# The expert stage of an attention and mixture-of-experts kernel: expert weights carried in the gathered rows, bias added ahead of the second layer, pair values loaded early, transposed rows copied by ScalarE

## The chip, the core and the metric

The kernel runs on one core of a Trainium2 chip, as one hand-ordered program per engine: TensorE (PE; its weight loads are a row of their own, PEld), VectorE (DVE), ScalarE (ACT), GpSimd (POOL) and SyncE (SP), which issues transfers. The metric is the device time of one execution in microseconds. Profiles come from one profiled execution.

## The reference

One layer over 2048 tokens of width 128 (32 sequences of 64): a retention-style cross attention with a residual, then a mixture of 8 experts, of which each token takes the one with the highest gate score.

```python
x = x + xattn(layernorm(x), ctx, ctx, ...)          # the stages before, not touched
z = layernorm(x)
scores = softmax(z @ Wg + bg)                       # 8 experts
mask = one_hot(argmax(scores), 8)                   # top 1
weight = sum(scores * mask)                         # its score
h = silu(einsum('btd,edh->bteh', z, W1) + b1)       # hidden width 512
o = einsum('bteh,ehd->bted', h, W2) + b2
x = x + sum(o * mask[..., None], axis=2) * weight
```

## The kernel before

The attention stages end near 75 us of the profiled span; the change leaves them alone. What follows is the expert stage.

**Routing.** The gate scores of all 16 tiles of 128 tokens lie token by partition. DVE finds for each token the best expert (`chosen`, `marks`), its rank of that expert and its weight (1 over the sum of exponentials), and from counts the place of each token in an order sorted by expert. Two matmuls and a chain of small DVE operations give `indices`, the token that stands at each of the 2048 sorted places. From the sorted order follow 23 **pairs** (`PAIRS`, 16 tiles and 8 experts, less 1): each pair is a tile of 128 sorted rows and one expert that has rows in it. `pair` holds for each the number 8 * tile + expert; pairs that are left over point to a block of zero weights.

**Rows.** SP writes the token rows into a table in DRAM, `token_rows`: the normalised row, the row itself (128 numbers each), and, in a last transfer after `weight_done`, `marks` (weight and rank of the chosen expert, L268 to L270). POOL then gathers the 16 sorted tiles with indirect transfers into `got_rows` (L337), after `indices_done` and all of those writes.

**The pair loop.** Each engine runs its own part for i = 0 to 22; buffers are double (`w1_now`, `hiddenT`, `y_bias`, the PSUM banks), and semaphores count.

- PE: `turn_rows(i+2)` transposes a gathered tile (L1049); `first_layer(i+1)` is 4 matmuls into a hidden bank (L1057), after slotT, the weights `w1_now` and the bank are there; `second_layer(i)` is 4 matmuls into a y bank (L1066), after the activation. Each fp32 matmul is two weight loads and two passes.
- ACT: `silu(i)`, 4 activations with the first bias (L499).
- DVE: `copy_slotT(i+2)` takes the transposed tile from PSUM (L786) and makes the tile's row of 8 weights from weight and rank (L787); `fetch_w1(i+2)` copies the expert's 128x512 first-layer weights to a fixed place (L781), after first layer i has read the buffer; `finish(i)` adds the second bias to the y bank (L794) and then weight times that onto the rows in `got_rows` (L801).
- POOL: the scatter of sorted tile t into the output (L342), after pair t + 7.

Tile and expert are known only on the chip. So each engine loads `pair[i]` into a register (`value_load`, a TENSOR_LOAD with a range check: L779 on DVE, L494 on ACT, L1052 on PE) and works out addresses from it with register instructions ahead of each operation; these are rows marked with a q (DVEq, PEldq) in the trace, and ISA or REGISTER_ALU where the order of instructions is shown. `START` = 2 is added to some semaphores at the beginning, so that waits on constants need no special first case.

Of the kernel before, what the change touches and what calls it, by code (L numbers as in the profile page):

```python
# [27 lines left out]
P = 128  # L28
# [16 lines left out]
ROW = 2 * D + 2  # L45
WEIGHT, RANK = 2 * D, 2 * D + 1
# [15 lines left out]
def build(nc, x, ctx, w_attn, g_b, out_b, w_gate, b_gate, w1, b1, w2, b2, consts, out):  # L62
    stack = ExitStack()
    with stack:
# [64 lines left out]
        marks = sb("marks", [P, TILES, 2])  # L129
# [23 lines left out]
        surplus = sb("surplus", [P, PAIRS])  # L153
        pair_f = sb("pair_f", [P, PAIRS])
        pair = sb("pair", [P, PAIRS], I32)
        row_weights = sb("row_weights", [P, 2 * P])
# [12 lines left out]
        y_bias = [sb(f"y_bias{r}", [P, D]) for r in range(2)]  # L169
# [13 lines left out]
        def const(name, *dims):  # L183
# [39 lines left out]
        hidden_done, silu_done, weighted, y_done, y_biased, out_done = map(  # L223
            sem, ("hidden_done", "silu_done", "weighted", "y_done", "y_biased", "out_done"))
# [4 lines left out]
        ring_counts = [slotT_copied, hidden_done, silu_done, y_done, y_biased]  # L229
# [5 lines left out]
        def _(sp):  # L235
# [32 lines left out]
            sp.wait_ge(weight_done, 1)  # L268
            with nc.allow_non_contiguous_dma(reason="one weight and one rank per token"):
                sp.dma_start(row_tiles[:, :, WEIGHT:ROW], marks[:, :, :]).then_inc(weights_out, 16)  # L270


        @block.gpsimd
        def _(pool):
# [65 lines left out]
            for t in range(TILES):  # L340
                pool.wait_ge(out_done, t + EXPERTS)
# [8 lines left out]
        def _(act):  # L350
# [141 lines left out]

            def silu(i, r):
                v = act.value_load(pair[0:1, bass.ds(i, 1)], min_val=0, max_val=2 * P - 1)  # L494
# [8 lines left out]

            for i in range(PAIRS):
                silu(i, i % 2)


        @block.vector
        def _(dve):
# [170 lines left out]
            def by_quarter(a):  # L680
# [10 lines left out]
            chain(nc.vector.tensor_reduce(marks[:, :, 1], rank_of_top[:, :, :], AX.X, ALU.max))  # L691
            nc.vector.tensor_tensor(chosen[:, :, :], rank_of_top[:, :, :],
                                    marks[:, :, 1:2].broadcast_to(te), ALU.is_equal).then_inc(chosen_done, 1)
# [66 lines left out]
            dve.wait_ge(dve_step, experted)  # L760
            step(nc.vector.tensor_scalar(surplus[:, :], pair_expert_f[:, :], float(EXPERTS), float(P), ALU.is_equal, ALU.mult))
# [4 lines left out]
            chain(nc.vector.tensor_scalar(pair_tile_f[:, :], pair_tile_f[:, :], float(TILES - 1), float(EXPERTS),  # L766
# [24 lines left out]
            def finish(i, r):  # L791
# [6 lines left out]
                if i >= 1:  # L798
                    dve.wait_ge(out_done, i)
# [5 lines left out]
            for i in range(2):  # L805
                fetch_w1(i, i)
            for t in range(2):
                copy_slotT(t)
# [362 lines left out]
```

## Time and profile before

| what | us |
|---|---|
| median of 3 runs | 159.93 (159.68 to 162.62) |
| the profiled execution's own time | 159.28 |
| its span in the trace | 157.2 |
| busy: PE, PEld, DVE, ACT, POOL | 126.8, 90.4, 102.3, 73.6, 61.2 |
| pair loop: first layer 0 to the last scatter's issue | 96.26 to 151.85 |

The span is what the trace covers; 2.08 us of the execution's own time lie around it. Busy times are sums over stages with different limits, so the stage of the pair loop is read by itself. A busy PE holds matmuls that overlap; its weight loads (PEld) show its pace better.

### The profile page before, as it was taken

The page shows a single profiled execution, that of the slowest core. Times are in us where ns is not written, and L with a number is a line of the kernel's source. Part 1 is how long each engine was busy: PE and PEld are TensorE (multiplying, and loading weights), DVE is VectorE, ACT ScalarE, POOL GpSimd, SP SyncE. Part 2 cuts the span into 40 slices and gives each one's busy share as a digit, 9 for nine tenths or more (in the row PEclk, how much of TensorE's full clock was granted, in tenths as well). Part 3 has the DMA queues.
Part 4 walks back from the last instruction along what each step waited for, and adds up shares of the span by engine and source line. Part 5 has one row for each costly group of instructions (what it writes and reads, how often), then busy time and mean ns, then how long its engine had stood idle before and what let it go on. Part 6 is the DMA issues. An engine that isn't in the chain of part 4 may idle for free.

```text
span 157.2 us, 3902 instructions
## 1 busy us (share of the span) xinstructions
PE 126.8 (81%) x1183; PEld 90.4 (57%) x1185; DVE 102.3 (65%) x291; ACT 73.6 (47%) x202; POOL 61.2 (39%) x78
## 2 busy tenths in 40 slices
PE   6795699999999596998841796888999988888820
PEld 2272466666666235674420333888988888788720
DVE  0478649889988796879539965466666664454320
ACT  3114955755854742258864001455445445445500
POOL 1145753985633300300000077777305433443440
PEclk9999999999999959999998558999999999999995
DMA  4999993000000000003372013333300011011010
GB/s 121 273 348 434 434 402 142 4 0 6 2 4 0 0 4 0 0 4 133 133 269 4 0 48 106 100 103 101 91 1 32 22 35 35 17 38 33 19 33 17
DMA packets 9747, 13.95 MB, mean 89 GB/s; under 512 B 3456, under 2 KB 7680, under 8 KB 9472
## 3 DMA queue, kind: packets, MB, share of 16 engines
q1 hardware_dynamic: 8160, 10.25, 18.3%
q0 software_dynamic: 1280, 3.16, 7.0%
q10 hardware_dynamic: 288, 0.30, 0.7%
q8 instruction: 10, 0.16, 0.4%
q14 instruction: 9, 0.07, 0.2%
HBM read 10.55 MB, written 3.16 MB: 87 GB/s over the span
## 4 chain that ended last, share of the span: by engine, by line
PE 45%; issue 13%; DVE 13%; POOL 11%; ACT 7%; DMA 4%; ACTq 1%; SPq 1%; DVEq 1%; POOLq 0%
PE product_banks L1066 9%; PE bank_y L1057 8%; PE score_banks L1057 8%; DMA x_all<-in_x 4%; ACT hiddenT L499 4%; PE bank_y L825 3%; DVE sim L568 3%; POOL q_sum L291 3%; PE score_banks L961 3%; POOL x_plus_b L306 3%; POOL xn L299 2%; POOL k_sum L285 2%; PE score_banks L955 2%; PE product_banks L903 2%; DVE in_lane L741 2%
## 5 line engine op out<-in xcount | busy, mean ns | idle before, releaser
L337 POOL DMA_INDIRECT got_rows<-token_rows,indices x16 | 16.4, 1025 | 30.0 <-DVE indices L753 25.4
L499 ACT ACTIVATE hiddenT<-bank_y,b_all 128x128 f32<-128x128 f32 x48 | 13.7, 368 | 26.8 <-PE bank_y L1057 26.8
L342 POOL DMA_INDIRECT out<-got_rows,indices x16 | 15.8, 984 | 25.2 <-DVE got_rows L801 25.2
L1066 PE MATMUL product_banks<-w_all,hiddenT 128*128 x184 | 24.4, 276 | 0.7 <-ACT hiddenT L499 0.7
L1066 PEld LDWEIGHTS product_banks<-w_all,hiddenT 128*128 128x128 f32 x184 | 22.4, 192 | 0.9 <-issue 0.9
L568 DVE TENSOR_TENSOR sim<-score_banks,cst 128x1024 f32<-128x1024 f32 x16 | 18.8, 1215 | 0.7 <-PE score_banks L888 0.7
L499 ACT ACTIVATE hiddenT<-score_banks,b_all 128x128 f32<-128x128 f32 x44 | 12.5, 368 | 11.7 <-PE score_banks L1057 11.7
L1057 PE MATMUL bank_y<-gateT,w_now 128*128 x96 | 13.8, 287 | 3.6 <-ACT hiddenT L499 2.1
L378 ACT ACTIVATE q_heads<-q_sum,cst 128x256 f32<-128x256 f32 x32 | 14.4, 504 | 4.8 <-POOL q_sum L291 4.8
L825 PE MATMUL bank_y<-warm 128*128 128x512 bf16 x31 | 13.1, 591 | 4.1 <-DVE slot_parts L729 2.7
L1057 PEld LDWEIGHTS bank_y<-gateT,w_now 128*128 128x128 f32 x96 | 11.6, 191 | 6.5 <-issue 6.2
L781 DVE COPY w_now<-w_all 128x512 f32 x23 | 10.2, 444 | 6.9 <-issue 3.2
L1057 PE MATMUL score_banks<-gateT,w_now 128*128 x88 | 12.7, 287 | 2.4 <-DVE w_now L781 0.8
L801 DVE SCALAR_TENSOR_TENSOR got_rows<-y_bias,row_weights,got_rows 128x128 f32 x23 | 8.1, 352 | 8.0 <-DVE y_bias L794 8.0
L794 DVE TENSOR_TENSOR y_bias<-product_banks,b_all 128x128 f32<-128x128 f32 x23 | 6.7, 291 | 10.0 <-PE product_banks L1066 9.3
L1057 PEld LDWEIGHTS score_banks<-gateT,w_now 128*128 128x128 f32 x88 | 10.6, 191 | 4.1 <-issue 3.9
L285 POOL TENSOR_TENSOR k_sum<-k_parts 128x256 f32<-128x256 f32 x8 | 5.8, 728 | 15.1 <-DVE k_parts L550 15.1
L903 PE MATMUL product_banks<-sim,values 64*32 64x256 f32 x256 | 9.2, 384 | 1.9 <-DVE sim L568 1.9
L580 DVE SCALAR_TENSOR_TENSOR ret_sum<-product_banks,cst,ret_sum 128x256 f32<-128x256 f32 x16 | 7.7, 483 | 4.7 <-ACT ret_sum L397 4.4
L888 PE MATMUL score_banks<-q_heads,k_sum 32*64 32x256 f32 x256 | 9.7, 412 | 1.4 <-ACT q_heads L378 1.4
L860 PE MATMUL bank_x<-ctxT,wat 128*128 128x256 f32 x32 | 8.7, 394 | 2.3 <-ACT xT L371 1.4
L825 PEld LDWEIGHTS bank_y<-warm 128*128 128x128 bf16 x33 | 4.1, 133 | 10.2 <-issue 5.8
(147 smaller groups left out, 214.7 us busy)
## 6 DMA issues: line engine op xcount, KB each, us to landing
w_all<-in_w SPq DMA_DIRECT2D x2, 2048.0 KB, 12.5
token_rows<-rows SPq DMA_DIRECT2D x4, 512.0 KB, 3.3
x_all<-in_x SPq DMA_DIRECT2D x4, 256.0 KB, 6.9
ctxT<-in_ctx SPq DMA_DIRECT2D x4, 256.0 KB, 7.6
cst<-in_consts SPq DMA_DIRECT2D x1, 748.0 KB, 6.4
b_all<-in_b SPq DMA_DIRECT2D x1, 512.0 KB, 17.1
wat<-in_w_attn SPq DMA_DIRECT2D x1, 448.0 KB, 4.9
cst<-in_consts ACTq DMA_DIRECT2D x1, 290.5 KB, 4.0
```

What stands on the lines that cost most here:

```text
L285: pool.tensor_tensor(k_sum[m % 2][:, :], k_parts[:, 0, :], k_parts[:, 1, :], ALU.add).then_inc(k_summed, 1)
L337: pool.indirect_dma_start(out=got_rows[:, t, :], out_offset=None, in_=token_rows[:, :], in_offset=bass.IndirectOffsetOnAxis(ap=indices[:, ...
L342: pool.indirect_dma_start(out=out[:, :], out_offset=bass.IndirectOffsetOnAxis(ap=indices[:, t:t + 1], axis=0), in_=got_rows[:, t, D:2 * D] ...
L378: last = nc.scalar.activation(q_heads[m % 2][:, g, :], q_sum[m % 2][:, :], ACT.Copy, scale=head_mask[:, g:g + 1])
L499: last = nc.scalar.activation(hiddenT[r][:, c, :], h_bank[:, P * c:P * c + P], ACT.Silu, bias=b1_all[:, bass.ds((v & (EXPERTS - 1)) * HC + ...
L568: nc.vector.tensor_tensor(sim[j][:, :, :].rearrange("p r (g i) -> p r g i", i=SEQ), score_banks[:, :, UNIT * j:UNIT * j + UNIT].rearrange( ...
L781: nc.vector.tensor_copy(w1_now[r][:, :], w1_all[:, bass.ds((v & (EXPERTS - 1)) * HIDDEN, HIDDEN)]).then_inc(w1_copied, 1)
L825: mm(bank_y[:, :], warm[:, 0:P], warm[:, :], start=True, stop=True)
L888: last = mm(score_banks[SEQ * b:SEQ * b + SEQ, r, UNIT * j:UNIT * j + UNIT], k_sum[m % 2][rows_of, keys], q_heads[m % 2][rows_of, :, queries],
L903: last = mm(out_of, values[m % 2][keys, j, Q * r:Q * r + Q], sim[j][keys, r, :], start=True, stop=True)
L1057: last = mm(hidden_banks[r][:, P * c:P * c + P], w1_now[r][:, P * c:P * c + P], slotT[:, bass.ds(((v >> 3) & (TILES - 1)) * P, P)], start= ...
L1066: last = mm(y_banks[r][:, 0:D], hiddenT[r][:, c, :], w2_all[:, bass.ds(((v & (EXPERTS - 1)) * HC + c) * D, D)], start=(c == 0), stop=(c == ...
```

## The change

A row of the table in DRAM grows from 258 to 265 numbers: instead of weight and rank it carries the weights of all 8 experts (the chosen one's, zeros for the others) and a ninth that is always zero. DVE makes these before the table is written (one memset and one product more in the routing), and `weight_done` counts to 2. The 16 instructions of L787, the zero block `row_weights` and three steps of the pair arithmetic go; `pair` becomes 16 * tile + expert, where expert 8 means a left-over pair and picks the zero.

In the pair loop, DVE no longer copies the transposed tiles; ACT does, two before `silu(0)` and one after each of the first 14 `silu(i)`. `finish(i)` becomes two multiply-adds on the gathered row: `add_b2(i)` adds weight * b2 before the second layer's result is waited for, and `add_y(i)` adds weight * y from PSUM. The buffers `y_bias` go, and the y bank's reader is now `add_y` (`out_done`, which gets the START offset). `load_pair` on DVE stands three pairs ahead, between `add_b2(i)` and `add_y(i)`; on PE two pairs ahead, between first layer i+1 and second layer i.

```diff
-ROW = 2 * D + 2
-WEIGHT, RANK = 2 * D, 2 * D + 1
+ROW = 2 * D + EXPERTS + 1
+PACK = 2 * EXPERTS
...
-            sp.wait_ge(weight_done, 1)
-            with nc.allow_non_contiguous_dma(reason="one weight and one rank per token"):
-                sp.dma_start(row_tiles[:, :, WEIGHT:ROW], marks[:, :, :]).then_inc(weights_out, 16)
+            sp.wait_ge(weight_done, 2)
+            with nc.allow_non_contiguous_dma(reason="a few weights per token"):
+                sp.dma_start(row_tiles[:, :, 2 * D:ROW], expert_weights[:, :, :]).then_inc(weights_out, 16)
...
+            def copy_slotT(t):
+                act.wait_ge(slotT_done, t + 1)
+                nc.scalar.activation(slotT[:, P * t:P * t + P], slot_banks[t % 2][:, 0:P], ACT.Copy).then_inc(slotT_copied, 1)
+
...
+            for t in range(2):
+                copy_slotT(t)
             for i in range(PAIRS):
                 silu(i, i % 2)
+                if i + 2 < TILES:
+                    copy_slotT(i + 2)
...
-            nc.vector.reciprocal(marks[:, :, 0], power_sum[:, :]).then_inc(weight_done, 1)
+            chain(nc.vector.reciprocal(top_weight[:, :], power_sum[:, :]))
+            nc.vector.memset(expert_weights[:, :, EXPERTS:EXPERTS + 1], 0.0).then_inc(weight_done, 1)
+            nc.vector.tensor_tensor(expert_weights[:, :, 0:EXPERTS], chosen[:, :, :],
+                                    top_weight[:, :].unsqueeze(2).broadcast_to(te), ALU.mult).then_inc(weight_done, 1)
...
+            def load_pair(i):
+                v = dve.value_load(pair[0:1, bass.ds(i, 1)], min_val=0, max_val=PACK * (TILES - 1) + EXPERTS)
+                experts[i] = dve.snap(v & (EXPERTS - 1))
+                tile = (v >> 4).with_bounds(max_val=TILES - 1)
+                tiles_at[i] = dve.snap(tile * ROW)
+                weights_at[i] = dve.snap(tile * ROW + (v & (PACK - 1)).with_bounds(max_val=EXPERTS))
...
+            def add_b2(i):
+                dve.wait_ge(out_done, START + i)
+                row = got_flat[:, bass.ds(tiles_at[i] + D, D)]
+                nc.vector.scalar_tensor_tensor(out=row, in0=b2_all[:, bass.ds(experts[i] * D, D)],
+                                               scalar=got_flat[:, bass.ds(weights_at[i] + 2 * D, 1)], in1=row,
+                                               op0=ALU.mult, op1=ALU.add).then_inc(b2_added, 1)
+
+            def add_y(i, r):
+                dve.wait_ge(b2_added, i + 1)
                 dve.wait_ge(y_done, START + i + 1)
...
             for i in range(PAIRS):
-                if i + 2 < TILES:
-                    copy_slotT(i + 2)
                 if i + 2 < PAIRS:
                     fetch_w1(i + 2, i % 2)
-                finish(i, i % 2)
+                add_b2(i)
+                if i + 3 < PAIRS:
+                    load_pair(i + 3)
+                add_y(i, i % 2)
...
             def second_layer(i, r):
-                v = pair_values.pop(i)
                 pe.wait_ge(silu_done, START + i + 1)
-                pe.wait_ge(y_biased, START + i - 1)
+                pe.wait_ge(out_done, START + i - 1)
...
                 if i + 1 < PAIRS:
                     first_layer(i + 1, 1 - i % 2)
+                if i + 2 < PAIRS:
+                    load_pair(i + 2)
                 second_layer(i, i % 2)
```

On DVE, in the pair loop, from the result of one pair to the next weights that are fetched, there stands before (L801 is the second half of `finish`, L786 and L787 are `copy_slotT`, L779 the register load, L781 `fetch_w1`):

```order
L801 REGISTER_ALU [waits out_done,weighted,y_biased]
L801 REGISTER_ALU
L801 ISA
L801 SCALAR_TENSOR_TENSOR got_rows<-y_bias,row_weights,got_rows 128x128
L786 COPY gateT<-score_banks 128x128 [waits slotT_done]
L787 TENSOR_SCALAR row_weights<-cst,got_rows 128x8
L779 TENSOR_LOAD pair
L779 ISA x2
L781 REGISTER_ALU [waits hidden_done]
L781 ISA
L781 COPY w_now<-w_all 128x512
```

and now, over one whole pass (L808 is `add_y`, L794 `fetch_w1`, L800 `add_b2`, L786 the register load):

```order
L808 SCALAR_TENSOR_TENSOR got_rows<-product_banks,got_rows 128x128 [waits y_done,b2_added]
L794 REGISTER_ALU [waits hidden_done]
L794 ISA
L794 COPY w_now<-w_all 128x512
L800 ISA [waits out_done]
L800 ISA
L800 REGISTER_ALU
L800 ISA
L800 SCALAR_TENSOR_TENSOR got_rows<-b_all,got_rows 128x128
L786 TENSOR_LOAD pair
L786 ISA x2
L808 SCALAR_TENSOR_TENSOR got_rows<-product_banks,got_rows 128x128 [waits y_done,b2_added]
```

The fetch now stands right behind `add_y`, with two register instructions ahead of it; copies, weights and load are gone from between them, and the load and `add_b2` stand ahead of the wait for `y_done`.

On PE, in the pair loop, from a transpose to the first matmul of a second layer, there stands before (L1049 transpose, L1052 register load, L1057 first layer, L1066 second layer):

```order
L1049 MATMUL score_banks<-cst,got_rows 128x128 [waits slotT_copied,got3]
L1052 TENSOR_LOAD pair
L1052 ISA x2
L1057 REGISTER_ALU [waits silu_done,w1_copied,slotT_copied]
L1057 REGISTER_ALU
L1057 ISA
L1057 MATMUL bank_y<-gateT,w_now 128x128 x4
L1066 REGISTER_ALU [waits y_biased,silu_done]
L1066 ISA
L1066 MATMUL product_banks<-w_all,hiddenT 128x128
```

and now (L1055 transpose, L1069 first layer, L1060 register load, L1077 second layer):

```order
L1055 MATMUL score_banks<-cst,got_rows 128x128 [waits slotT_copied,got3]
L1069 ISA [waits silu_done,w1_copied,slotT_copied]
L1069 MATMUL bank_y<-gateT,w_now 128x128 x4
L1060 TENSOR_LOAD pair
L1060 ISA x2
L1077 REGISTER_ALU [waits out_done,silu_done]
L1077 ISA
L1077 MATMUL product_banks<-w_all,hiddenT 128x128
```

The load and its check moved from ahead of the first layer to ahead of the second, and the first layer has one register instruction behind its waits instead of three.

On DVE, in the routing, from the reduction for the chosen rank to the scan of the counts (L703 before, L712 now), there stands before:

```order
L691 TENSOR_REDUCE marks<-rank_of_top 128x16 [waits dve_step]
L692 TENSOR_TENSOR chosen<-rank_of_top,marks 128x128 [waits dve_step]
L695 TENSOR_REDUCE power_sum<-powers 128x16 [waits powers_done]
L696 RECIPROCAL marks<-power_sum 128x16 [waits dve_step]
L703 SCALAR_TENSOR_TENSOR counts_to<-cst,score_banks 128x128 [waits ranks_done,chosen_done]
```

and now:

```order
L697 TENSOR_REDUCE best_rank<-rank_of_top 128x16 [waits dve_step]
L698 TENSOR_TENSOR chosen<-rank_of_top,best_rank 128x128 [waits dve_step]
L701 TENSOR_REDUCE power_sum<-powers 128x16 [waits powers_done]
L702 RECIPROCAL top_weight<-power_sum 128x16 [waits dve_step]
L703 MEMSET expert_weights 128x16 [waits dve_step]
L704 TENSOR_TENSOR expert_weights<-chosen,top_weight 128x16x8
L712 SCALAR_TENSOR_TENSOR counts_to<-cst,score_banks 128x128 [waits ranks_done,chosen_done]
```

A memset and a product stand between the reciprocal and the scan, and `weight_done` comes after them.

## Rows read from the trace of the kernel before

**Rows 1.** The page, part 2: granted TensorE clock, 40 slices of 3.93 us.
```profile
PEclk9999999999999959999998558999999999999995
```

**Rows 2.** Busy time by stretch (start:end length, then each engine, PEclk, DMA).
```profile
100.83:130.95 30.12, 27.33 (x220) 24.94 (x220) 19.41 (x65) 14.81 (x52) 14.50 (x15) 1.00 0.20 57
130.95:146.55 15.60, 14.16 (x112) 13.03 (x112) 7.19 (x20) 7.63 (x28) 6.87 (x7) 1.00 0.09 27
```

**Rows 3.** Timeline, 110.89 to 114.6 us: start, length, engine, line [idle before].
```profile
110.89 0.97 PEld L1066 LDWEIGHTS product_banks<-w_all,hiddenT 128*128 128x128 f32 x8
...
112.20 0.29 DVE L794 TENSOR_TENSOR y_bias<-product_banks,b_all 128x128 f32<-128x128 f32 x1 [0.49 <-PE product_banks L1066]
112.83 0.35 DVE L801 SCALAR_TENSOR_TENSOR got_rows<-y_bias,row_weights,got_rows 128x128 f32 x1 [0.34 <-DVE y_bias L794]
...
113.09 0.28 DVE L786 COPY gateT<-score_banks 128x128 f32<-128x128 f32 x1
...
113.30 0.28 DVE L787 TENSOR_SCALAR row_weights<-cst,got_rows 128x8 f32<-128x8 f32 x1
...
113.74 0.43 DVE L781 COPY w_now<-w_all 128x512 f32 x1 [0.17 <-issue]
...
114.57 0.19 PEld L1057 LDWEIGHTS bank_y<-gateT,w_now 128*128 128x128 f32 x1 [0.54 <-issue]
```

**Rows 4.** Timeline at 132.05 us: the same copy where no slot copy precedes it.
```profile
132.05 0.43 DVE L781 COPY w_now<-w_all 128x512 f32 x1 [0.49 <-issue]
```

**Rows 5.** One line's instructions, 112 to 114 us: DVE's register work of L779.
```profile
L779 DVEq TENSOR_LOAD <-pair x1: 315/315/315, 112.9 to 112.9; - x1
L779 DVEq FUSED_REGOPS  x1: 190/190/190, 113.3 to 113.3; - x1
```

**Rows 6.** One line's instructions, 102 to 150 us: PE's register work of L1052, L1057.
```profile
L1052 PEldq TENSOR_LOAD <-pair x20: 297/299/312, 101.7 to 145.2; - x20
L1052 PEldq FUSED_REGOPS  x20: 151/151/151, 102.1 to 145.6; - x20
...
L1057 PEldq ALU_OP  x40: 36/36/41, 102.5 to 146.3; - x40
```

**Rows 7.** Timeline, 107.3 to 109.3 us: a stretch of PE without a gap.
```profile
107.38 0.97 PEld L1057 LDWEIGHTS score_banks<-gateT,w_now 128*128 128x128 f32 x8
...
108.27 0.97 PEld L1066 LDWEIGHTS product_banks<-w_all,hiddenT 128*128 128x128 f32 x8
...
109.16 0.14 PEld L1049 LDWEIGHTS score_banks<-cst,got_rows 128*128 128x128 f32 x1
```

**Rows 8.** Timeline, 83 to 98 us: the way into the expert stage.
```profile
83.67 0.25 DVE L696 RECIPROCAL marks<-power_sum 128x16 f32<-128x16 f32 x1
...
84.06 0.42 DVE L703 TENSOR_TENSOR_SCAN counts_to<-cst,score_banks 128x128 f32<-128x128 f32 x1
...
90.84 1.22 POOL L337 DMA_INDIRECT got_rows<-token_rows,indices  x1 [25.43 <-DVE indices L753]
```

**Rows 9.** Timeline, 146.5 to 152 us: the last pair and its scatter.
```profile
146.55 0.97 PEld L1057 LDWEIGHTS bank_y<-gateT,w_now 128*128 128x128 f32 x8 [0.29 <-issue]
...
149.28 0.97 PEld L1066 LDWEIGHTS product_banks<-w_all,hiddenT 128*128 128x128 f32 x8 [0.87 <-issue]
...
150.59 0.29 DVE L794 TENSOR_TENSOR y_bias<-product_banks,b_all 128x128 f32<-128x128 f32 x1 [0.86 <-PE product_banks L1066]
...
151.85 0.98 POOL L342 DMA_INDIRECT out<-got_rows,indices  x1 [0.86 <-DVE got_rows L801]
```

**Rows 10.** Costliest groups by form (count, then busy us, mean ns, idle before).
```profile
L580 DVE SCALAR_TENSOR_TENSOR ret_sum<-product_banks,cst,ret_sum 128x256 f32<-128x256 f32 x16 | 7.7, 483 | 4.7 <-ACT ret_sum L397 4.4
...
L452 ACT ACTIVATE retT<-score_banks 128x512 f32<-128x512 f32 x2 | 1.2, 588 | 0.7 <-PE score_banks L973 0.7
...
L649 DVE COPY retT<-product_banks 128x512 f32<-128x512 f32 x1 | 0.7, 691 | 1.2 <-PE product_banks L973 1.2
```

**Rows 11.** DMA issues (KB each, us to landing).
```profile
token_rows<-marks SPq DMA_DIRECT2D x1, 16.0 KB, 3.9
```

More of the change, by code:

```diff
@@ L765, in _ @@
             chain(nc.vector.tensor_tensor(pair_tile_f[:, :], pair_lead[:, :], const("iota")[:, 0:PAIRS], ALU.add))
-            chain(nc.vector.tensor_scalar(pair_tile_f[:, :], pair_tile_f[:, :], float(TILES - 1), float(EXPERTS),
+            chain(nc.vector.tensor_scalar(pair_tile_f[:, :], pair_tile_f[:, :], float(TILES - 1), float(PACK),
                                           ALU.min, ALU.mult))
-            chain(nc.vector.scalar_tensor_tensor(out=pair_f[:, :], in0=pair_expert_f[:, :], scalar=float(last),
-                                                 in1=pair_tile_f[:, :], op0=ALU.min, op1=ALU.add))
@@ L770, in _ @@
-            nc.vector.tensor_tensor(pair[:, :], pair_f[:, :], surplus[:, :], ALU.add).then_inc(pairs_known, 1)
+            dve.wait_ge(dve_step, experted)
+            nc.vector.tensor_tensor(pair[:, :], pair_expert_f[:, :], pair_tile_f[:, :], ALU.add).then_inc(pairs_known, 1)
             dve.wait_ge(expert_w_in, 64)
             dve.wait_ge(pairs_known, 1)
-            pair_values = {}
+            got_flat = got_rows[:, :, :].rearrange("p t r -> p (t r)")
+            experts, tiles_at, weights_at = {}, {}, {}
@@ L791, in finish @@
-            def finish(i, r):
-                v = pair_values.pop(i)
-                dve.wait_ge(y_done, START + i + 1)
-                nc.vector.tensor_tensor(y_bias[r][:, :], y_banks[r][:, 0:D],
-                                        b2_all[:, bass.ds((v & (EXPERTS - 1)) * D, D)], ALU.add).then_inc(y_biased, 1)
-                dve.wait_ge(y_biased, START + i + 1)
-                dve.wait_ge(weighted, 1 + min(i + 1, TILES))
-                if i >= 1:
-                    dve.wait_ge(out_done, i)
-                row = got_rows[:, bass.ds((v >> 3) & (TILES - 1), 1), D:2 * D].rearrange("p a d -> p (a d)")
-                nc.vector.scalar_tensor_tensor(out=row, in0=y_bias[r][:, :], scalar=row_weights[:, bass.ds(v, 1)], in1=row,
+            def add_b2(i):
[4 more added lines that the diff above has]
+                                               op0=ALU.mult, op1=ALU.add).then_inc(b2_added, 1)
@@ L802, in finish @@
+            def add_y(i, r):
+                dve.wait_ge(b2_added, i + 1)
+                dve.wait_ge(y_done, START + i + 1)
+                row = got_flat[:, bass.ds(tiles_at[i] + D, D)]
+                nc.vector.scalar_tensor_tensor(out=row, in0=y_banks[r][:, 0:D],
+                                               scalar=got_flat[:, bass.ds(weights_at[i] + 2 * D, 1)], in1=row,
                                                op0=ALU.mult, op1=ALU.add).then_inc(out_done, 1)
-            nc.vector.memset(row_weights[:, P:2 * P], 0.0).then_inc(weighted, 1)
```

51 lines of the change are left out of this document (22 added, 29 removed).

## Prediction

> **What bounds the kernel now.** I read the granted clock first: the pair loop (96.26 to 151.85 us) runs at full clock, 2.4 GHz, and the only low stretch near it lies in the routing ahead of it [rows 1]. Then the busy time by stretch, which gives the pace. The first stretch runs from first layer 2 to first layer 15 and holds 13 pairs with a transpose (13 x 17 weight loads, 220 of the 221 recorded): 30.12 / 13 = 2.32 us a pair. The second, first layer 15 to 22, holds 7 pairs without: 15.60 / 7 = 2.23 [rows 2]. PE alone would be faster. Where it meets no gap, a second layer's weight loads start 0.89 us after those of the first layer, the transpose's 0.89 after that, and that one takes 0.14 [rows 7]: 1.92 us a pair with a transpose, 1.78 without. So 0.4 us a pair is a wait.
>
> The timeline shows for what. Follow one result: second layer 5 starts loading at 110.89, `y_bias` starts 1.31 later, the multiply-add on the rows 0.63 after that, the slot copy 0.26, the row weights 0.21, the fetch of weights 0.44, and first layer 8 starts 0.83 after the fetch began (0.43 for the copy, 0.40 until PE loads) [rows 3]. That is 3.68 us, and 0.89 later comes second layer 7, where it begins again: 4.57 us for two pairs, 2.29 a pair, which is the pace of rows 2. The loop is bound by DVE's order: the fetch for first layer i+3 stands behind the finish of pair i. Without copies it stands there still, 0.49 us of idle in front of it while the pair value is loaded [rows 4].
>
> **The change, part by part.** *DVE's chain.* Now `add_y` comes straight from PSUM and the fetch right behind it. I leave 1.31 from the weight loads to `add_y`, as for `y_bias`. From a multiply-add to the next queued DVE operation it is 0.26 (L801 to L786 [rows 3]), then 0.43 for the copy. Of the 0.40 until PE starts, two of three register instructions fall away, 0.04 each by their length [rows 6], more with the gaps between them: I take 0.30. Sum 1.31 + 0.26 + 0.43 + 0.30 = 2.30, with 0.89 it is 3.19 for two pairs, 1.60 a pair. This is below PE's 1.92 and 1.78, so the wait goes and PE is late next.
>
> *ACT's loop.* First layer, activation, second layer on the same buffer takes 2.73 us where nothing else is in its way (146.55 to 149.28 [rows 9]); with the second layer's 0.89 and a transpose's 0.14 two pairs need 3.76, so 1.88 a pair, and 1.81 without the transpose. With transposes PE's 1.92 decides, without them ACT's 1.81. The copy that ACT gains stands behind `silu(i)` and is needed a whole pair later; it costs nothing while ACT has room for it, and its 14.81 us of work for 13 pairs [rows 2], 1.14 a pair, leave 0.78 at PE's pace. If that cover were gone, it would cost its own length, at most the 0.59 of a copy four times as wide [rows 10].
>
> A rule speaks against this move. Here a 128x512 copy from PSUM took 0.588 us on ACT and 0.691 on DVE [rows 10], so ACT is the cheaper by 0.10. The Trainium skill's page "ScalarE: Activation LUTs" (Rules for kernel authors) says to use VectorE, not ScalarE, for simple operations, as the faster per element. [...] For this shape the measurement differs and decides; I take 0.
>
> *DVE's own pass.* It must fit into 1.8 us. Engine work: copy 0.43, `add_b2` 0.35 like L801 [rows 3], `add_y` between that and the 0.48 of a multiply-add from PSUM twice as wide [rows 10], nearer to the first: 1.14. Register work: from the load's start to the fetch it was 0.84 (112.9 to 113.74 [rows 3, 5]), and `add_b2` has four instructions of its own, between 0.04 and 0.19 each [rows 5, 6], 0.16 to 0.76: 1.0 to 1.6 in all. The register work runs beside the engine: the load started at 112.9, ahead of the slot copy and row weights that stand before it in the program [rows 3, 5], and the fetch had 0.17 of idle in front of it with three operations to hide behind, 0.49 with one [rows 3, 4]. In the new order `add_b2` and the weight copy cover it. So I take the larger of the two sums, and DVE isn't the bound; fully exposed they would add up to 2.1 to 2.9.
>
> *PE's load.* 0.30 and a check of 0.15 [rows 6] now stand in front of the second layer. While they run, PE has the first layer's 0.89 queued. I take 0; without that cover it would be 0.45 or more a pair.
>
> *The routing* gets a product over 128x128, 0.29 like `y_bias` [rows 3], and a small memset, between nothing and the same again, ahead of the scan; 0.14 us of idle stands there (83.92 to 84.06 [rows 8]). The scan leads to the indices and these to the first gather, so it is on the path: 0.15 to 0.45 us, taken as 0.25. The table's last write has the same 2048 pieces, 36 bytes each instead of 8. It landed in 3.9 us [rows 11], near 88 us, and the first gather starts at 90.84 [rows 8], so there are 2.7 us to spare; I take 0. Gathered rows are 265 numbers instead of 258 long, and the three steps of pair arithmetic that go lay beside the gather: 0.
>
> *The loop's start.* `silu(0)` stands behind a second slot copy (at most 0.59 late), but first layer 2 no longer waits for a fetch behind two copies and two row weights (about 1 us of DVE work). Between -0.5 and +0.6, taken as 0.
>
> *The end.* The last scatter starts 1.26 after `y_bias` [rows 9]; one operation with its gap, 0.63 [rows 3], falls out.
>
> *Sum.* 13 x (2.32 - 1.92) = 5.2, 7 x (2.23 - 1.81) = 2.9, plus 0.63, less 0.25: 8.5 us. Two loops within 0.04 of each other are not met exactly in every pair, so I give back 0.03 on each of 20 pairs: 7.9. From the profiled execution's 159.28 that leaves 151.4; the median of the runs lies 0.65 above that execution, and I say **151.5 us**.
>
> **The rivals.**
>
> *The load isn't early.* The order of instructions shows that only the load and its check moved; the address arithmetic still stands behind each wait. If DVE's pass is too long for its place, the load's 0.84 comes back into the chain: 2.30 + 0.84 + 0.89 = 4.03, 2.02 a pair, or up to 2.2 if PE's 0.45 shows too. For it: the four new register instructions, of which no row gives a length. Against it: the overlap in rows 3 to 5. At 2.15 the gain is 13 x 0.17 + 7 x 0.08 + 0.4 = 3.2, so 156; at 2.02, 153.5.
>
> *DVE becomes the bound (slower).* Engine and register work of a pass one after the other, at the middle of the exposed sums, 2.6 us a pair: 20 x (2.6 - 2.29) = 6.2 lost, 0.4 gained elsewhere, 165. It turns slower than before from 2.31 a pair. Against it: register work would have to wait for each engine operation, and rows 3 and 5 show a load that did not.
>
> *The gather starts late.* If the 36-byte pieces took 4.5 times the 3.9 us, 17.5, the gather would begin some 11 us late, and from 14.5 us on the gain is gone; if half of the 3.9 is fixed, 10.7 us, it begins 4.1 late, 155.6. Against it: the number of pieces is the same. The Trainium skill's page "DMA: Bandwidth & Descriptors" (Specifications) gives 512 bytes as the least transfer for full rate, with read-modify-write below; both sizes are below, so by it the price stays. No run yet shows it.
>
> *The clock.* The return to 2.4 GHz comes just at the loop's start [rows 1]. If the shifted routing put it off by one slice of 3.93 us at half speed, the loop would lose 1.9: 153.4.
>
> **How the numbers follow.** Forecast 0.72, the load not early 0.12, DVE the bound 0.05, a late gather 0.05, the clock 0.06. The range 149.5 to 155.5 runs from the sum without give-back and with the best start (8.5 + 0.5, the 0.65 not added, 150.3), less 0.8 for a routing and transposes that may cost less than taken, up to the better half of the first rival, and leaves out about 2 in 10. Two per cent, about what a measurement of this kernel can tell from no change, is 3.2 us, a time of 156.7: faster 0.90, within it 0.05 (the first rival's worst), slower 0.05.
>
> **What would show it.** First layers about 1.92 us apart with transposes and 1.81 without; PE's weight loads without gaps; the fetch some 0.26 behind `add_y` and over 0.5 ahead of its first layer; ACT's copy right behind the activations; the scan about 0.25 later; one multiply-add between the last second layer and the last scatter. It is wrong if `add_y` starts long after its second layer, with the load in front of it, if PE's gaps move from the first to the second layer, or if the first gather waits for the weights' write.

## The result and the profile after

The changed kernel took **149.52 us** (median of 4 runs, 148.98 to 150.75) against 159.93 (median of 3 runs of the kernel before beside them, 159.68 to 160.99): ratio 0.934, 95% interval 0.925 to 0.944, so faster. Here and below, runs over 1.5% longer than the fastest of their kernel are left out of medians and ratios; here it is one of before, 162.62. The profiled execution took 150.75 us with a span of 149.0 and is the slowest of its four, while the one of before (159.28, span 157.2) lies below all the runs of before. The two traces differ by 8.2 us of span, the medians by 10.4.

The pair loop now runs at PE's own pace where it transposes, and 0.02 us a pair above it where it doesn't. These are its busy times by stretch, for the same two stretches as [rows 2] (start:end length, then PE, PEld, DVE, ACT, POOL busy, PEclk, DMA):

```profile
101.71:126.26 24.55, 24.55 (x223) 24.55 (x221) 13.82 (x39) 16.45 (x63) 14.88 (x15) 1.00 0.27 72
126.26:138.95 12.69, 12.69 (x114) 12.69 (x113) 7.25 (x21) 8.05 (x29) 6.82 (x8) 1.00 0.12 38
```

That is 24.55 / 13 = 1.89 us a pair with a transpose and 12.69 / 7 = 1.81 without. PEld is busy for the whole length of both, where it had gaps before (a weight load's record is 0.19 long and the next starts 0.11 after it, so a gap under 0.08 doesn't show in this sum). Without transposes such a gap is there: first layers come 1.79 and 1.83 us apart in turn, because every other second layer starts 0.05 late. One such second layer starts at 127.21, 0.17 after the weight load ahead of it, and the activation that it waits for ended at 126.98: this is ACT's loop, as the prediction had it. One pair in the timeline of the changed kernel (start, length, engine, line, [idle before]) answers to [rows 3]:

```profile
113.99 0.97 PEld L1077 LDWEIGHTS product_banks<-w_all,hiddenT 128*128 128x128 f32 x8
114.21 0.35 DVE L800 SCALAR_TENSOR_TENSOR got_rows<-b_all,got_rows  x1 [0.16 <-issue]
...
114.88 0.14 PEld L1055 LDWEIGHTS score_banks<-cst,got_rows 128*128 128x128 f32 x1
115.00 0.97 PEld L1069 LDWEIGHTS score_banks<-gateT,w_now 128*128 128x128 f32 x8
115.27 0.35 DVE L808 SCALAR_TENSOR_TENSOR got_rows<-product_banks,got_rows 128x128 f32 x1 [0.70 <-PE product_banks L1077]
115.48 0.29 ACT L493 ACTIVATE gateT<-score_banks 128x128 f32<-128x128 f32 x1
115.53 0.42 DVE L794 COPY w_now<-w_all 128x512 f32 x1
115.89 0.97 PEld L1077 LDWEIGHTS product_banks<-w_all,hiddenT 128*128 128x128 f32 x8
...
116.89 0.97 PEld L1069 LDWEIGHTS bank_y<-gateT,w_now 128*128 128x128 f32 x8
```

Second layer at 113.99, `add_y` 1.28 later, the fetch 0.26 after that, done at 115.95, and its first layer at 116.89: the weights lie ready for 0.94 us. `add_y` itself waits 0.70 for PE. DVE has room on both sides, and PE's weight loads follow one another without a gap, eight in 0.89 us.

In the routing (answering to [rows 8]) the product and the memset stand ahead of the scan:

```profile
85.28 0.25 DVE L702 RECIPROCAL top_weight<-power_sum 128x16 f32<-128x16 f32 x1
85.59 0.27 DVE L704 TENSOR_TENSOR expert_weights<-chosen,top_weight 128x128 f32<-128x128 bf16 x1
85.62 0.07 DVE L703 MEMSET expert_weights<- 128x16 f32 x1
85.78 0.41 DVE L712 TENSOR_TENSOR_SCAN counts_to<-cst,score_banks 128x128 f32<-128x128 f32 x1
...
92.56 1.22 POOL L335 DMA_INDIRECT got_rows<-token_rows,indices  x1 [26.64 <-DVE indices L762]
```

From reciprocal to scan it is 0.50 us against 0.39. Scan to first gather is 6.78 as before, and the gather waits for `indices`, not for the weights' write, which lands in time though it takes a little longer (DMA issues, KB and us to landing, against [rows 11]):

```profile
token_rows<-expert_weights SPq DMA_DIRECT2D x1, 72.0 KB, 5.0
```

At the end of the loop (answering to [rows 9]) one operation is gone between the last second layer and the last scatter, 0.62 us from `add_y` to the scatter instead of 1.26 from `y_bias`:

```profile
141.69 0.97 PEld L1077 LDWEIGHTS product_banks<-w_all,hiddenT 128*128 128x128 f32 x8 [0.86 <-issue]
...
142.96 0.35 DVE L808 SCALAR_TENSOR_TENSOR got_rows<-product_banks,got_rows 128x128 f32 x1 [0.65 <-PE product_banks L1077]
143.58 0.98 POOL L340 DMA_INDIRECT out<-got_rows,indices  x1 [0.85 <-DVE got_rows L808]
```

**Where the 8.2 us of span came from.** 13 x (2.317 - 1.888) = 5.58 and 7 x (2.229 - 1.813) = 2.91 from the pace, 0.64 at the end, less 0.11 in the routing. First gather to first layer 0 took 4.45 instead of 5.42 us, +0.97; first layer 0 to first layer 2 took 4.70 instead of 4.57, -0.13. This makes 9.86. The missing 1.6 us lie ahead of the routing, in code that the change leaves alone: the transpose of the logits starts at 82.77 instead of 81.16. The windows show what differs there. Before first, changed second, the stretch in which the granted clock is lowest in the later attention stage:

```profile
56.00:60.00 4.00, 3.49 (x52) 0.98 (x44) 3.96 (x5) 1.13 (x3) 0.00 (x0) 0.72 0.00 0
```

```profile
60.00:64.00 4.00, 3.27 (x9) 2.64 (x10) 2.10 (x4) 0.93 (x5) 0.00 (x0) 0.64 0.00 0
```

Before, the low stretch fell where DVE is the busy engine (3.96 of 4.00) and PE's weight loads take 0.98; after, it fell where PE's weight loads take 2.64 and DVE 2.10. It moves from one execution to the next. Two experiments bear out its price: with no such stretch there (bias behind the second layer, below) the first gather came at 90.79, as before (90.84), and with one at 60.9 to 64.3 us (only the copies moved) at 92.41, as in the changed kernel (92.56).

The +0.97 ahead of first layer 0 isn't the change's alone either. Half clock lasted until 4.96 us after the first gather before and until 2.64 us after it here. In the experiment with the bias behind the second layer the loop starts as in the changed kernel, and half clock lasted until 4.5 us after the gather. From first gather to first layer 2 it took as long as before (before, changed, bias behind; the third number from the right is the granted clock):

```profile
90.84:100.83 9.99, 8.24 (x39) 4.66 (x38) 5.26 (x22) 2.28 (x8) 7.85 (x8) 0.75 0.32 85
```

```profile
92.56:101.71 9.15, 7.54 (x38) 4.52 (x37) 3.23 (x13) 2.90 (x11) 7.31 (x7) 0.85 0.32 88
```

```profile
90.79:100.74 9.95, 8.17 (x38) 4.69 (x37) 2.88 (x12) 2.90 (x11) 7.82 (x8) 0.77 0.31 84
```

So what can be put down to the change is 5.58 + 2.91 + 0.64 - 0.11 = 9.0 us and what the loop's start gives, which depends on the clock: nothing in that comparison, 0.84 in this one. The same pair of kernels measured once more (last experiment) gave 159.61, the median of 6 runs, and 150.31: 9.3 us.

Since the clock differs so from one execution to the next, the experiments are compared first by their pace in the pair loop, which ran at full clock in the stretches used, and then by their times.

### The profile page after: what moved, and what is told of

Read it like the earlier page. It is cut to its first block, busy times and chain, and to the rows that moved or that the text cites. A ratio compares the mean times of both kernels' runs of the same rounds, so it can differ in the third digit from the quotient of the medians.

```text
span 149.0 us, 3839 instructions
## 1 busy us (share of the span) xinstructions
PE 121.9 (82%) x1183; PEld 90.1 (61%) x1185; DVE 94.8 (64%) x258; ACT 76.6 (51%) x218; POOL 61.3 (41%) x78
## 4 chain that ended last, share of the span: by engine, by line
PE 46%; DVE 15%; POOL 12%; issue 12%; ACT 5%; DMA 4%; DVEq 1%; SPq 1%; ACTq 1%; POOLq 0%
PE product_banks L1077 14%; PE bank_y L1069 7%; PE score_banks L1069 6%; DMA x_all<-in_x 4%; POOL q_sum L289 3%; DVE sim L574 3%; PE score_banks L969 3%; POOL x_plus_b L304 3%; POOL xn L297 3%; PE score_banks L963 2%; POOL k_sum L283 2%; PE product_banks L911 2%; PE score_banks L954 2%; PE bank_y L954 2%; DVE in_lane L750 2%
## 5 line engine op out<-in xcount | busy, mean ns | idle before, releaser
L1077 PE MATMUL product_banks<-w_all,hiddenT 128*128 x184 | 24.7, 277 | 1.5 <-ACT hiddenT L501 1.5
L1077 PEld LDWEIGHTS product_banks<-w_all,hiddenT 128*128 128x128 f32 x184 | 22.3, 191 | 1.8 <-issue 1.8
L808 DVE SCALAR_TENSOR_TENSOR got_rows<-product_banks,got_rows 128x128 f32 x23 | 8.1, 351 | 16.6 <-PE product_banks L1077 16.6
L833 PE MATMUL bank_y<-warm 128*128 128x512 bf16 x31 | 12.2, 560 | 4.2 <-DVE slot_parts L738 2.7
L1069 PE MATMUL bank_y<-gateT,w_now 128*128 x96 | 12.8, 276 | 0.6 <-DVE w_now L794 0.6
L1069 PEld LDWEIGHTS bank_y<-gateT,w_now 128*128 128x128 f32 x96 | 11.7, 192 | 0.8 <-issue 0.8
L1069 PE MATMUL score_banks<-gateT,w_now 128*128 x88 | 11.7, 276 | 0.2 <-ACT gateT L493 0.2
L794 DVE COPY w_now<-w_all 128x512 f32 x23 | 9.9, 431 | 3.1 <-issue 1.7
L800 DVE SCALAR_TENSOR_TENSOR got_rows<-b_all,got_rows x23 | 8.2, 355 | 4.7 <-issue 3.6
L493 ACT ACTIVATE gateT<-score_banks 128x128 f32<-128x128 f32 x16 | 4.7, 292 | 12.4 <-PE score_banks L1055 12.4
L1069 PEld LDWEIGHTS score_banks<-gateT,w_now 128*128 128x128 f32 x88 | 10.7, 192 | 0.4 <-issue 0.4
L310 POOL TENSOR_TENSOR ret_gate<-retT,gateT 128x512 f32<-128x512 f32 x4 | 5.1, 1279 | 13.0 <-DVE retT L586 13.0
```

The source lines that it names most:

```text
L794: nc.vector.tensor_copy(w1_now[r][:, :], w1_all[:, bass.ds(experts[i] * HIDDEN, HIDDEN)]).then_inc(w1_copied, 1)
L833: mm(bank_y[:, :], warm[:, 0:P], warm[:, :], start=True, stop=True)
L1069: last = mm(hidden_banks[r][:, P * c:P * c + P], w1_now[r][:, P * c:P * c + P], slotT[:, bass.ds(tiles_at[i], P)], start=True, stop=True)
L1077: last = mm(y_banks[r][:, 0:D], hiddenT[r][:, c, :], w2_all[:, bass.ds(experts[i] * (HC * D) + c * D, D)], start=(c == 0), stop=(c == HC - 1))
```

## The experiments

The theory was the prediction's: DVE's chain for two pairs (3.19 us after the change) has a budget, PE's 3.78 with transposes and ACT's 3.62 without, and whatever keeps the chain below it costs nothing. Its rival was that some one part carries the gain. "Pace" stands for first layer 2 to 15 (13 pairs with a transpose) and 15 to 22 (7 without): 2.32 / 2.23 before, 1.89 / 1.81 after.

### One part undone

**Slot copies back on DVE** (ahead of the fetch; ACT only does its activations):

```diff
-                nc.scalar.activation(slotT[:, P * t:P * t + P], slot_banks[t % 2][:, 0:P], ACT.Copy).then_inc(slotT_copied, 1)
+                nc.vector.tensor_copy(slotT[:, P * t:P * t + P], slot_banks[t % 2][:, 0:P]).then_inc(slotT_copied, 1)
```

> The changed kernel with the slot copies back on DVE, ahead of the fetch. Theory (a budget): DVE's chain for two pairs, 3.19 us by the prediction, only has to stay under PE's 3.78 (13 pairs with a transpose, 1.89 each as measured after the change) and ACT's 3.62 (7 pairs without). The copy adds 0.28: 3.47, still under both. Pace stays 1.89 and 1.81; the loop's start may gain up to 0.9 because the first activation no longer stands behind the second copy; time 148.8 to 149.7. Rival (the move to ACT is what pays): half of 0.28 comes back in each of 13 pairs, 1.8 us, 151.3.

Measured: pace 1.89 / 1.81, 148.81 us, ratio 0.931 (0.924 to 0.938). The move to ACT is not what pays in the loop. The start of the loop differs as expected. In the changed kernel `silu(0)` stands behind the second slot copy on ACT:

```profile
96.55 0.28 ACT L493 ACTIVATE gateT<-score_banks 128x128 f32<-128x128 f32 x1 [10.61 <-PE score_banks L1055]
...
98.31 0.28 ACT L493 ACTIVATE gateT<-score_banks 128x128 f32<-128x128 f32 x1 [1.49 <-PE score_banks L1055]
...
99.33 1.14 ACT L501 ACTIVATE hiddenT<-bank_y,b_all 128x128 f32<-128x128 f32 x4 [0.73 <-issue]
```

It starts 2.32 us after first layer 0 (97.01), and 0.73 of that is its own register load, which comes only after the copy. With the copies on DVE it starts 1.38 after it, and first layer 2 comes 3.78 after first layer 0 instead of 4.70:

```profile
96.30 0.97 PEld L1069 LDWEIGHTS bank_y<-gateT,w_now 128*128 128x128 f32 x8 [1.41 <-issue]
...
97.60 0.49 DVE L786 COPY gateT<-score_banks 128x128 f32<-128x128 f32 x2 [1.49 <-PE score_banks L1055]
97.68 1.14 ACT L497 ACTIVATE hiddenT<-bank_y,b_all 128x128 f32<-128x128 f32 x4 [13.07 <-PE bank_y L1069]
```

**Second bias behind the second layer again** (`y_bias`, then one multiply-add):

```diff
+                nc.vector.tensor_tensor(y_bias[r][:, :], y_banks[r][:, 0:D],
+                                        b2_all[:, bass.ds(experts[i] * D, D)], ALU.add).then_inc(b2_added, 1)
```

> The changed kernel with the second bias added behind the second layer again (y + b2, then one multiply-add on the row). Theory (budget): 3.19 + 0.63 = 3.82 us for two pairs, 1.91 a pair in both stretches, against 1.89 and 1.81: 13 x 0.02 + 7 x 0.10 + 0.64 at the end = 1.6 us lost, 151.1. Rival (this part carries the gain): half of 0.63 in each of 20 pairs and 0.64 at the end, 6.9 us lost, 156.4.

Measured: pace 1.97 / 1.96, 152.62 us, ratio 0.955 (0.949 to 0.962). Near the budget's figure, 0.06 a pair above it (why, isn't shown); far from the rival's.

**DVE's load in front of its fetch again:**

```diff
                 if i + 2 < PAIRS:
+                    load_pair(i + 2)
                     fetch_w1(i + 2, i % 2)
                 add_b2(i)
-                if i + 3 < PAIRS:
-                    load_pair(i + 3)
                 add_y(i, i % 2)
```

> The changed kernel with DVE's pair load back in front of its fetch, behind add_y. Theory (budget): the fetch follows add_y's start after 0.84 instead of 0.26, 3.19 + 0.58 = 3.77 us for two pairs, 1.89 a pair: nothing lost with transposes, 7 x 0.08 = 0.5 without, 150.0. Rival (the early load carries the gain, as in the prediction's first rival): 4.03 for two pairs, 2.02 a pair, 3.2 us lost, 152.7.

Measured: pace 1.92 / 1.96, 151.88 us, ratio 0.947 (0.937 to 0.957). The pace is the budget's within 0.03 and 0.07; the time lies between the two.

**Both of these:**

> The changed kernel with both the bias behind the second layer and DVE's load in front of its fetch. Theory (budget): 3.19 + 0.63 + 0.58 = 4.40 us for two pairs, 2.20 a pair in both stretches: 13 x 0.31 + 7 x 0.39 + 0.64 = 7.4 us lost, 156.9; much more than the two parts lose one by one (1.6 + 0.5), because together they overrun what PE and ACT leave. Rival (each part has its own share, and shares add): 1.6 + 0.5 = 2.1 us lost, 151.6.

Measured: pace 2.28 / 2.23, 158.70 us, ratio 0.992 (0.985 to 1.000). By their paces the parts alone cost 13 x 0.08 + 7 x 0.15 = 2.1 and 13 x 0.03 + 7 x 0.15 = 1.4 us in the loop, together 13 x 0.39 + 7 x 0.42 = 8.0: the budget's signature. In the timeline of this kernel the chain is back: second layer, `y_bias`, multiply-add, and a fetch that comes 0.84 behind it:

```profile
113.51 0.97 PEld L1072 LDWEIGHTS product_banks<-w_all,hiddenT 128*128 128x128 f32 x8 [0.16 <-issue]
...
114.81 0.29 DVE L800 TENSOR_TENSOR y_bias<-product_banks,b_all 128x128 f32<-128x128 f32 x1 [0.41 <-PE product_banks L1072]
115.50 0.35 DVE L806 SCALAR_TENSOR_TENSOR got_rows<-y_bias,got_rows 128x128 f32 x1 [0.39 <-DVE y_bias L800]
...
116.34 0.43 DVE L795 COPY w_now<-w_all 128x512 f32 x1 [0.49 <-PE bank_y L1064]
```

### One part done on the kernel before

**Only the copies moved to ACT** (row weights stay on DVE):

> The kernel before with only the slot copies moved to ACT (row weights stay on DVE). Theory (budget): the fetch waits for the pair's register load, 0.84 from its start beside the multiply-add, and that isn't shortened, so the 0.21 of the copy falls into the load's shadow: pace 2.30 and 2.23, time 159.5 to 160.5. Rival (the copy is on the path): half of 0.21 in each of 13 pairs, 1.4 us gained, 159.0 or less.

Measured: pace 2.28 / 2.33, 161.07 us, ratio 1.010 (1.004 to 1.016): no gain, a little slower, with 5.47 us from first layer 0 to first layer 2 instead of 4.57. Long and short pairs alternate here, and the second stretch holds an odd number of them, so 2.33 against 2.23 is partly where it was cut.

**Only DVE's load early:**

> The kernel before with only DVE's pair load moved ahead of the wait for the second layer. Theory (budget): with copies the 0.17 of idle ahead of the fetch goes, 0.16 of 4.57 for two pairs, 13 x 0.08 = 1.1; without copies the fetch follows the multiply-add after 0.26 instead of 0.84, 7 x 0.29 = 2.0. Pace 2.24 and 1.94, 3.1 us gained, 157.3. Rival (a register load of 0.84 is in the chain in full): 20 x 0.42 = 8.4, cut by PE's pace to 8.0, 152.4.

Measured: pace 2.23 / 2.11, 157.62 us, ratio 0.990 (0.983 to 0.997). The pairs with copies are as the budget had them, those without stay 0.17 slower (2.11 for 1.94). The agreement is luck, as the experiment after the next shows: PE no longer waits for DVE here.

**Only the bias ahead:**

> The kernel before with only the second bias added ahead of the second layer's wait (weights still in the row-weight table). Theory (budget): 0.63 of 4.57 goes, 3.94 for two pairs, 13 x 0.31 + 7 x 0.31 + 0.64 at the end = 6.8 us gained, pace 2.01 and 1.92, time 153.6. Rival (DVE is full, so the added operation costs what the removed one gave): pace unchanged at 2.32 and 2.23, only the end's 0.64 gained, 159.8.

Measured: pace 2.19 / 2.16; 156.33 us in a single run, so without an interval. The budget had 2.01 / 1.92, the rival 2.32 / 2.23; neither is right.

**Bias ahead and DVE's load early:**

> The kernel before with the bias ahead and DVE's load early; copies and row weights stay on DVE, nothing else of the change. Theory (budget): 4.57 - 0.63 - 0.16 = 3.78 us for two pairs with copies, which is PE's own 3.78, and under 3.62 without: pace 1.89 to 1.95 and 1.81, time 149.3 to 150.5, as the whole change. Rival (the copies and row weights on DVE are a further part of what had to go): their 0.49 stays in the chain, 4.06 for two pairs, 2.03 a pair with copies, 13 x 0.14 = 1.8 us behind the whole change, 151.3 or more.

Measured: pace 2.19 / 2.16, 156.83 us, ratio 0.989 (0.971 to 1.007). The second edit added nothing to the first, and both theories miss. By DVE's chain the pace should have been 1.89. The timeline shows that DVE is not late: the fetch is done at 113.98, and first layer 7 starts only at 115.26, after 0.17 us of empty PE in which no other engine is waited for.

```profile
113.56 0.42 DVE L784 COPY w_now<-w_all 128x512 f32 x1
...
114.06 0.97 PEld L1080 LDWEIGHTS product_banks<-w_all,hiddenT 128*128 128x128 f32 x8
...
114.95 0.14 PEld L1063 LDWEIGHTS score_banks<-cst,got_rows 128*128 128x128 f32 x1
115.26 0.97 PEld L1071 LDWEIGHTS score_banks<-gateT,w_now 128*128 128x128 f32 x8 [0.17 <-issue]
```

What stands there is PE's own register work. The instruction with which PE waits for `w_now` and for the bank ahead of a first layer is a row of the trace; 51 ns is its shortest length, where nothing is waited for. (In the kernel before, the one at 114.0 lasted 0.205 us, to just behind the end of the fetch of [rows 3], 113.74 + 0.43.) Over the loop (min/median/max ns), in the kernel before:

```profile
L1055 PEldq EVENT_SEMAPHORE  x20: 51/210/772, 102.4 to 145.8; - x20
```

and in this experiment:

```profile
L1069 PEldq EVENT_SEMAPHORE  x20: 51/51/51, 105.9 to 147.5; - x20
```

The two single edits show the same, first only the bias ahead, then only DVE's load early:

```profile
L1062 PEldq EVENT_SEMAPHORE  x20: 51/51/72, 105.5 to 147.0; - x20
```

```profile
L1062 PEldq EVENT_SEMAPHORE  x19: 51/51/268, 103.6 to 143.2; - x19
```

Either one alone frees PE from waiting for DVE, so what leaves DVE's chain beyond that gains next to nothing (2.19 / 2.16 with both).

In the kernel with bias and load put back into the changed kernel, where DVE's chain binds alone, it is longer:

```profile
L1062 PEldq EVENT_SEMAPHORE  x20: 117/594/861, 102.4 to 145.3; - x20
```

So in the kernel before PE waited for DVE by a median of only 0.16 us a pair; take that wait away, as here, and PE's load (0.30), its check and three address instructions in front of each first layer hold the pace at 2.19 (2.23 and 2.11 with only DVE's load early). The theory of one chain falls. The new one has two, DVE's at 4.57 us for two pairs and, hidden close behind it, one through PE's load, at 4.38 by this measurement (2 x 2.19). The last two edits tell it apart from the old one.

**The changed kernel with PE's load back in front of the first layer, nothing else:**

```diff
                 if i + 1 < PAIRS:
+                    load_pair(i + 1)
                     first_layer(i + 1, 1 - i % 2)
-                if i + 2 < PAIRS:
-                    load_pair(i + 2)
```

> The changed kernel with PE's pair load back in front of the first layer, nothing else. Theory formed after the runs on the kernel before: there the first layer started some 1.13 us after its register load did (0.30 load, 0.15 and 0.02 check, three more register instructions and their gaps), and the load could start only some 0.3 us into the second layer ahead of it, so that with 2.73 from a first layer to its second layer two pairs take about 0.32 + 1.13 + 2.73 = 4.18 us, 2.09 a pair, and 2.00 if the two address instructions that are worked out early in this kernel (0.18 with gaps) are left out: 20 x 0.11 to 0.24, 2.7 to 5 us lost, 152 to 154.5. Rival (the prediction's term: a second layer's 0.89 of queued work covers the load, cost 0): pace 1.89 and 1.81, 149.5.

Measured: pace 2.10 / 2.10, 154.99 us, ratio 0.971 (0.963 to 0.978). This is the dearest single part to undo, 4.7 us beside the changed kernel on the same chip (150.31, below), and DVE has nothing to do with it: PE's wait for the weights stays at its 51 ns. The load starts only 0.5 us into the second layer ahead of it:

```profile
L1060 PEldq TENSOR_LOAD <-pair x1: 298/298/298, 111.8 to 111.8; - x1
L1060 PEldq FUSED_REGOPS  x1: 151/151/151, 112.2 to 112.2; - x1
L1060 PEldq SEQ_ASSERT  x1: 18/18/18, 112.4 to 112.4; - x1
```

```profile
111.28 0.97 PEld L1077 LDWEIGHTS product_banks<-w_all,hiddenT 128*128 128x128 f32 x8
...
112.18 0.14 PEld L1055 LDWEIGHTS score_banks<-cst,got_rows 128*128 128x128 f32 x1
...
112.69 0.63 PEld L1069 LDWEIGHTS bank_y<-gateT,w_now 128*128 128x128 f32 x5 [0.37 <-issue]
```

Load at 111.8, first layer at 112.69, 0.37 us of empty PE. In every second pair it shows (1.9 and 2.3 alternate).

**The kernel before with the bias ahead and both loads early; copies and row weights stay on DVE:**

> The kernel before with the bias ahead and both pair loads early, on DVE and on PE; slot copies and row weights stay on DVE, the row of the table stays as it was. Theory (two chains, DVE's and PE's, each above PE's own pace, and both had to be cut): DVE's is 1.3 + 0.26 + 0.21 + 0.20 + 0.43 + 0.30 + 0.89 = 3.59 us for two pairs, under 3.78; PE's load is behind the first layer. Pace 1.89 and 1.81, the end's 0.64 gained, no cost in the routing or at the loop's start: 148.5 to 150.3. Rival (the move of copies and row weights was needed): pace 2.0 or more with copies, 151 or more.

Measured: pace 1.99 / 1.87, 151.89 us, ratio 0.950 (0.942 to 0.959). Of the whole change's pace this has 13 x 0.32 + 7 x 0.36 = 6.7 of 8.5 us. The rival's figures are the nearer, but not its reason: a fetch is done at 116.28 and its first layer starts at 116.98, and PE's wait for the weights has a median of 51 ns. PE's register work is the bound again, now by itself. One pair of it, with starts in tenths:

```profile
L1066 PEldq TENSOR_LOAD <-pair x1: 300/300/300, 115.0 to 115.0; - x1
L1066 PEldq FUSED_REGOPS  x1: 151/151/151, 115.3 to 115.3; - x1
L1066 PEldq SEQ_ASSERT  x1: 18/18/18, 115.6 to 115.6; - x1
L1083 PEldq ALU_OP  x1: 32/32/32, 115.7 to 115.7; - x1
L1083 PEldq FUSED_REGOPS  x4: 55/55/55, 115.8 to 116.3; - x4
L1074 PEldq ALU_OP  x2: 36/36/36, 116.7 to 116.8; - x2
```

There is hardly a rest in it: some 0.65 us for load and check, 1.0 for the second layer's five address instructions and the wait instructions behind them, 0.3 for the first layer's three (the third, at 116.9, isn't shown). Between 104.9 and 128.9 us there are 13 loads, so 24.0 / 12 = 2.00 us from one to the next, which is the pace. The changed kernel has one address instruction in front of the first layer (0.09 us) instead of these three, and no more rows than this one with its load; how its program saves the other two isn't shown. That this, and no other difference between the two kernels, makes the last 0.1 was read from the trace and not tried alone. Nor was PE's load early on the kernel before with nothing else, or the changed kernel with only the row weights back on DVE.

### The changed kernel and the copies on DVE, once more

> The changed kernel once more, beside the next one on the same chip: pace 1.89 and 1.81, 149 to 149.9.

> The changed kernel with the slot copies on DVE once more. Theory: 0.9 us less from first layer 0 to first layer 2 and the same pace, 148.3 to 149.0, about 0.9 below the changed kernel beside it. Rival (what the start gives is taken back by another wait, or was one execution's clock): the same time as the changed kernel.

Measured on the same chip: 150.31 us, ratio 0.940 (0.934 to 0.947), and 150.37, ratio 0.937 (0.930 to 0.944). Paces are 1.89 / 1.81 in both, and first layer 0 to 2 is 4.71 against 3.78. But from the first gather, ACT's first copy comes sooner than DVE's, which stands behind two fetches, so from first gather to first layer 2 it is 9.44 against 8.84 us, 0.6 and not 0.92, and the times of the runs don't separate the two. No kernel tried is shown to beat the changed one. ACT for the first copy and DVE for the second might have both advantages; it wasn't tried.

## Why the prediction was right, and where it wasn't

**The bound.** DVE's order did set the pace before, and freeing it was needed: with bias and load put back, it returns (2.28 / 2.23). But the prediction saw one chain where there were two. It followed one result from a DVE wait to the next and did not look at how long PE really waited for it, 0.16 us of the 0.4 a pair. Cutting DVE's chain alone gave 2.32 to 2.19; PE's load early gave 1.99, and the last 0.1 goes with PE's fewer address instructions, by the trace alone.

**PE's load.** It was taken as 0 where it now stands, behind the first layer, and that holds: no gaps there with transposes, and the 0.05 without them are a wait for ACT. The step that failed in it is what the old place had cost: nothing was credited. The sum was right all the same, because the pace after the change was not built up from savings but read from stretches in which neither chain stood (0.89 + 0.89 + 0.14, and the last pair of [rows 9]).

**The pace after.** Forecast 1.92 and 1.81, measured 1.89 and 1.81: 8.5 us for the loop against 8.1. The transpose's 0.14 was the length of its weight load; from its start to the next load it is 0.12 (114.88 to 115.00). The 0.03 a pair given back for two nearly equal loops (0.6 in all) was not lost. DVE's chain to its fetch came as worked out, 1.28 + 0.26 (forecast 1.31 + 0.26).

**ACT's copy.** It costs 292 ns a piece, DVE's cost 284, and it hides in the pairs. The Trainium skill's page "ScalarE: Activation LUTs" (Rules for kernel authors) would have VectorE do relu, max, min, add and mul, as up to about 3 times faster per element in bf16; a copy of fp32 is not among them, and here the two are 0.008 us apart, so the trace shows no price of that kind. What it costs is order, at the loop's start: `silu(0)` comes 0.94 us later than with the copies on DVE, beyond the 0.59 that the prediction allowed, since the register load is late too. From first gather to first layer 2 the copies on ACT cost 0.6 us beside those on DVE at the same clock (9.44 and 8.84). Against the kernel before, the term's 0 was off by 0.84 in the trace (9.15 and 9.99), but at a like clock the changed start took 9.95: there the 0 is right.

**Routing and end.** 0.11 against 0.25, since memset and product overlap; the end 0.64 against 0.63. (Of the pair arithmetic two operations go, not three; the 0 taken for it isn't touched.) **The weights' write** took 5.0 us instead of 3.9 for 4.5 times the bytes. So the bytes set little of the price; whether the number of pieces, which stayed, sets the rest no run shows. The first gather, 6.7 us after the write's start at 85.89, did not wait. The Trainium skill's page "DMA: Bandwidth & Descriptors" (Specifications) puts both sizes below its 512 bytes; that the price would not change at all was the prediction's reading and not the page's words, and it is off by 1.1 us.

**The rivals.** DVE is not the bound (0.70 of idle ahead of `add_y`), its register work does run beside the engine, the gather is not late, the loop starts at full clock. The first rival's price was too high: it set the load's 0.84 on top of a chain that holds 0.26 of it already, and with the load put back the pace is 1.92 and 1.96, not 2.02. DVE's exposed sums make 2.1 to 2.7 us and not 2.9, with their middle at 2.4 and not 2.6; the forecast doesn't hang on it, that rival's 165 does.

**The number.** From the median of before that was known (159.93) the forecast was a gain of 8.4 us, and 10.4 came: 149.52 against 151.5, 0.02 above the low edge of the range, and that it lies inside is luck. The sum itself was 7.9, and the 151.5 took up only 0.1 of the 0.65 by which the median lay above the profiled execution. What the traces put down to the change is 9.0 and the loop's start: 0.6 that was given back and not lost, 0.4 for pairs of 1.89 instead of 1.92, and 0.14 in the routing. The second measurement of the pair, 9.3, agrees with that; why the first gave 10.4 isn't shown.

## What to carry to other kernels

When a loop has several parts that are late together, undoing each part alone tells what it holds up, and doing each alone can tell almost nothing: here three single edits to the kernel before gained at most some 2%, two of them together no more, and the whole 6.6%. Before a chain is called the bound, look at how long the engine at its end really waits for it, by the length of its wait instruction, and what its own instructions would take without that wait. Register loads and address arithmetic of values known only on the chip belong behind the matmuls that cover them, on PE as much as on DVE: moved back ahead of its first layer, PE's load was the dearest single part here, 4.7 us.

## What the hardware showed that was not expected

PE's register instructions took some 0.09 to 0.13 us from start to start where their records show 0.03 to 0.06 (with one of 0.23 among the five between 115.7 and 116.3), and a register load with its check some 0.65 (0.30, 0.15 and 0.02 by their records). So a load, eight address instructions and the waits between them filled 2.00 us a pair, more than the 1.89 of the 17 weight loads that they serve: there, by the trace, PE's instruction stream and not its array set the pace. And a stretch of half clock (1.2 of 2.4 GHz) in an earlier stage came near 55 to 59 us in one execution (0.60 granted) and near 61 to 65 in another (0.57), and the code behind it came 1.6 us later in the second.
